# A gated attention layer and an MLP on eight cores: the output's transpose by DMA, its product moved to the end of the step

### What is the reference?

```python
# x: (16, 2048, 1024); H = 4 heads, K = V = 256, M = 64 slots
q = swish(x @ Wq); k = swish(x @ Wk); v = x @ Wv
f = log_sigmoid(x @ Wf) / 8;  s = 1 - exp(f)
for t in range(T):                       # per batch and head
    hk = hk * exp(f_t) + outer(k_t, s_t)          # K x M
    p  = softmax(q_t @ hk / 16)
    hv = hv * exp(f_t)[:, None] + outer(s_t, v_t) # M x V
    o_t = p @ hv
o  = o * rsqrt(mean(o*o) + 1e-5) * g_norm_w
x1 = layernorm(x + o @ Wo)
h  = x1 @ W1 + b1
a  = relu(h + (cos(th)*wr + sin(th)*wi) * 0.1 * wi * sin(th + 0.1*h))
y  = layernorm(x1 + a @ W2 + b2)
```

### What was edited?

The output of a unit is transposed by a DMA instead of by TensorE and a copy by VectorE. Its norm stands on VectorE behind the logits of the next step, and Wo's product at the very end of that step; the residual follows at the start of the step after. The norm of x1 is applied by ScalarE (it was GpSimd), with a small product added on GpSimd for its bias, and is one step later. The gate and value products stand ahead of the state's update products on TensorE, and the gates' cumulative product ahead of the transposes of p. The keys of units 2 and 3 are transposed by DMA as well. The loads of x come in two halves of two pieces each, and Wo in eight pieces. x1's transpose for the first MLP chunk is cut in four. In the last step, six W1 products use other PSUM banks.

```diff
-    KD = 4
+    KD = 2
...
-                e.wait_ge(S["pe_D"], updates_before(u - 3))
+                if u >= 4:
+                    e.wait_ge(S["pe_D"], updates_before(u - 3))
...
+            def out_transpose(u):
+
+                e.wait_ge(S["dv_on"], 4 * u + 4)
+                if u >= 1:
+                    e.wait_ge(S["pe_A"], u)
+                e.dma_start(out=ofm[:], in_=otm[:].rearrange("p r h f -> p (r h f)"), transpose=True
+                            ).then_inc(S["d_oT"], 16)
+
+            def store_x1(u):
+                e.wait_ge(S["ac_x1f"], u + 1)
+                e.dma_start(out=x1f_h.ap()[u * 128:(u + 1) * 128, :], in_=x1f[:]).then_inc(S["d_sxf"], 16)
+
             decay(0)
             for u in range(NU):
-                if KD <= u + 2 < NU and has_update(u + 2):
-                    key_transpose(u + 2)
+                if u >= 1:
+                    out_transpose(u - 1)
                 if u >= 2:
                     e.wait_ge(S["dv_res"], 2 * (u - 1))
                 e.dma_start(out=xres[u % 2][:], in_=x_h.ap()[u * 128:(u + 1) * 128, :]
                             ).then_inc(S["d_xres%d" % (u % 2)], 16)
+                if 2 <= u < NU - 2 and has_update(u + 2):
+                    key_transpose(u + 2)
...
+                if u < 2:
+                    key_transpose(u + 2)
+                if u == NU - 1:
+
+                    e.wait_ge(S["d_w2c"], 16 * 16)
+                    e.wait_ge(S["pe_fill"], idx[("v", NU - 1, 1)] + 1)
+                    e.wait_ge(S["d_oT"], 16 * (NU - 1))
+                    e.dma_start(out=w2[0][:], in_=w2b_h.ap()[:, 0:8, :]).then_inc(S["d_w2_0"], 16)
+                if u >= 2:
+                    store_x1(u - 2)
+                if 5 <= u < 9:
+                    i = u - 5
+                    e.wait_ge(S["d_sxb"], 16 * (i + 1))
+                    e.dma_start(out=x1t[:, :, i * 128:(i + 1) * 128], in_=x1b_h.ap()[i * 128:(i + 1) * 128, :],
+                                transpose=True).then_inc(S["d_x1t"], 16)
+            out_transpose(NU - 1)
+            store_x1(NU - 2)
...
+            def load_x(c, first, last, n):
+
+                step = (last - first) // n
+                for dc in range(first, last, step):
+                    e.dma_start(out=xc[c % 2][:, dc:dc + step], in_=xt_h.ap()[c, :, dc:dc + step]
+                                ).then_inc(S["d_x%d" % (c % 2)], 16)
...
                 e.wait_ge(S["po_rs"], u + 1)
-                if u >= 1:
-                    e.wait_ge(S["d_sxf"], 16 * u)
-                    e.wait_ge(S["d_sxb"], 16 * u)
-                e.tensor_scalar(x1f[:], x1p[:], sml[:, 41:42], sml[:, 45:46], ALU.subtract, ALU.mult
-                                ).then_inc(S["po_x1f"], 1)
-                e.wait_ge(S["po_x1f"], u + 1)
+                e.tensor_scalar(sml[:, 46:47], sml[:, 41:42], sml[:, 45:46], -1.0, ALU.mult, ALU.mult
+                                ).then_inc(S["po_nm"], 1)
+
+            def store_x1b(u):
+                e.wait_ge(S["ac_x1f"], u + 1)
                 e.dma_start(out=x1b_h.ap()[u * 128:(u + 1) * 128, :], in_=x1f[:]).then_inc(S["d_sxb"], 16)
...
-                e.wait_ge(S["dv_Z"], u + 1)
-                e.tensor_tensor(sml[:, 36:40], sml[:, 4:8], sml[:, 4:8], ALU.mult).then_inc(S["po_zz"], 1)
-                e.wait_ge(S["po_zz"], 2 * u + 1)
-                e.tensor_scalar(sml[:, 8:12], sml[:, 36:40], 256.0 * EPS, 0.0, ALU.mult, ALU.add).then_inc(S["po_zz"], 1)
-                if u + 1 < NU:
-                    gate_P(u + 1)
...
+                    e.wait_ge(S["dv_hv"], n + 1)
+                    e.wait_ge(S["d_ebc%d" % (u % 2)], 16 * eb_uses[u])
+                    e.tensor_tensor(hvb[(u + 1) % 2][:], hvt[:], ebc[u % 2][:].rearrange("p (r a) -> p r a", a=1)
+                                    .broadcast_to([128, 2, 256]), ALU.mult).then_inc(S["po_hvb"], 1)
+                e.wait_ge(S["dv_Z"], u + 1)
+                e.tensor_tensor(sml[:, 36:40], sml[:, 4:8], sml[:, 4:8], ALU.mult).then_inc(S["po_zz"], 1)
+                e.wait_ge(S["po_zz"], 2 * u + 1)
+                e.tensor_scalar(sml[:, 8:12], sml[:, 36:40], 256.0 * EPS, 0.0, ALU.mult, ALU.add).then_inc(S["po_zz"], 1)
+                if u >= 2:
+                    x1_stats(u - 2)
+                    x1_norm(u - 2)
+                if u + 1 < NU:
+                    gate_P(u + 1)
+                if u % 4 == 3 and u // 4 + 2 < NC:
+                    load_x(u // 4 + 2, 4, 8, 2)
...
+                if u >= 2:
+                    store_x1b(u - 2)
                 if u % 4 == 2 and u // 4 + 2 < NC:
...
-                    load_x(u // 4 + 2)
...
+                    load_x(u // 4 + 2, 0, 4, 2)
...
-                        e.wait_ge(S["d_x%d" % (c % 2)], 16 * (c // 2 + 1))
+                        e.wait_ge(S["d_x%d" % (c % 2)], 16 + 64 * (c // 2))
...
-            def out_transpose(u):
-                e.wait_ge(S["dv_on"], 4 * u + 4)
-                for i in range(8):
-                    k = tr(psb[2][:, i * 128:(i + 1) * 128], otm[:, i // 4, i // 2 % 2, (i % 2) * 128:(i % 2) * 128 + 128],
-                           i == 0, i == 7)
-                k.then_inc(S["pe_oT"], 1)
-
             def out_product(u):
-                e.wait_ge(S["dv_oTe"], u + 1)
+                e.wait_ge(S["d_oT"], 16 * (u + 1))
                 if u == 0:
-                    e.wait_ge(S["d_wo"], 16)
+                    e.wait_ge(S["d_wo"], 16 * 8)
...
                 if u < KD:
-                    if u >= 2:
-                        e.wait_ge(S["dv_res"], 2 * (u - 1))
...
                 k.then_inc(S["pe_L"], 1)
+                product(m[0])
+                if u + 1 == NU:
+                    e.wait_ge(S["dv_res"], 2 * (u - 1))
+                product(m[1])
...
-                        e.wait_ge(S["dv_res"], 2 * (u - 1))
+                        e.wait_ge(S["dv_res"], 2 * (u - 1) - 1)
...
+                    if u >= 2:
+                        e.wait_ge(S["dv_res"], 2 * (u - 1))
...
                     k.then_inc(S["pe_D"], 1)
-                product(m[0])
-                product(m[1])
-                if u >= 1:
-                    out_transpose(u - 1)
-                if f[1] is not None:
-                    product(f[1])
+                product(f[1])
+                if u + 1 < NU:
+                    if u >= 1:
+                        e.wait_ge(S["dv_on"], 4 * u)
+                    gates(u + 1)
 
                 e.wait_ge(S["dv_p2"], u + 1)
...
                 k.then_inc(S["pe_T"], 1)
-                if u >= 1:
-                    if has_update(u):
-                        e.wait_ge(S["dv_hv"], updates_before(u) + 1)
-                    out_product(u - 1)
-                if u + 1 < NU:
-                    gates(u + 1)
+                product(f[2])
 
                 e.wait_ge(S["dv_PP"], u + 1)
...
-                product(f[2])
+                if f[3] is not None:
+                    product(f[3])
 
                 if u + 1 < NU:
                     e.wait_ge(S["ac_enb"], u + 2)
+                if u >= 1:
+                    e.wait_ge(S["dv_on"], 4 * u)
...
                     k.then_inc(S["pe_O"], 1)
-                if f[3] is not None:
-                    product(f[3])
                 if m[2] is not None:
                     product(m[2])
-            for f in range(18, 22):
+
+                if u >= 1:
+                    if has_update(u):
+                        e.wait_ge(S["dv_hkT"], updates_before(u) + 1)
+                        e.wait_ge(S["dv_hv"], updates_before(u) + 1)
+                    elif u + 1 < NU:
+                        e.wait_ge(S["dv_res"], 2 * (u - 1))
+                    else:
+                        e.wait_ge(S["dv_u"], w1_no(0, 13) + 1)
+                    out_product(u - 1)
+            for f in range(18, 26):
                 product(("w1", 0, f))
-            out_transpose(NU - 1)
-            for f in range(22, 25):
-                product(("w1", 0, f))
+            e.wait_ge(S["dv_res"], 2 * (NU - 1))
             out_product(NU - 1)
...
-            def evict_oT(u):
-                v.wait_ge(S["pe_oT"], u + 1)
-                v.tensor_copy(ofm[:].rearrange("p a t -> p (a t)"), psb[2][:]).then_inc(S["dv_oTe"], 1)
...
-                if u >= 4:
-                    normalise_out(u - 1)
+                if u >= 2:
+                    residual(u - 2, 0)
+                    residual(u - 2, 1)
...
-                if 1 <= u < 4:
-                    normalise_out(u - 1)
                 for it in tails[1]:
                     w1_tail(*it[1:])
+                if u >= 1:
+                    normalise_out(u - 1)
+                v.wait_ge(S["ac_e1"], u + 1)
+                v.tensor_tensor(p2[:].rearrange("p (h m) -> p h m", h=4), e1[:],
+                                eb[u % 2][:].rearrange("p (h m) -> p h m", h=4), ALU.mult).then_inc(S["dv_p2"], 1)
                 if upd:
...
-                v.wait_ge(S["ac_e1"], u + 1)
```

(134 more changed lines are left out.)

### What does the profiler show before the change?

How to read it: one execution, slowest core, us unless ns; L and a number is a source line. 1 busy time by engine, 2 the same in 40 slices (tenths; PEclk the granted TensorE clock), 3 DMA queues, 4 the chain that set the end, 5 groups by cost and what they waited for, 6 DMA issues and landing times.

```text
span 1526.0 us, 25321 instructions; the slowest of 8 cores (1517.5 to 1526.0 us)
## 1 busy us (share of the span) xinstructions
PE 1482.5 (97%) x8240; PEld 713.5 (47%) x8240; DVE 691.4 (45%) x1357; ACT 565.0 (37%) x1095; POOL 519.2 (34%) x817
## 2 busy tenths in 40 slices
PE   5999998999999999999999999999999999999997
PEld 2454554555555554444444444444444444444443
DVE  0155443444454446662562552543642642733632
ACT  1565555555655555630230330320320421411310
POOL 2056665665666666642202202103102102003012
PEclk9999999999999999999999999999999999999998
DMA  9936769655757578797003013022021031031001
GB/s 151 150 78 122 127 123 124 153 112 129 131 120 140 113 128 144 159 234 231 27 6 120 15 36 103 0 68 71 1 70 69 1 84 55 1 97 70 15 28 56
DMA packets 105549, 139.63 MB, mean 92 GB/s; under 512 B 72878, under 2 KB 77004, under 8 KB 103500
## 3 DMA queue, kind: packets, MB, share of 16 engines
q1 hardware_dynamic: 92748, 95.54, 24.7%
q0 software_dynamic: 12672, 42.47, 17.1%
HBM read 114.89 MB, written 50.36 MB: 108 GB/s over the span
## 4 chain that ended last, share of the span: by engine, by line
PE 88%; DVE 3%; DMA 3%; issue 2%; POOL 1%; SPq 1%; ACT 1%; DVEq 0%; POOLq 0%; ACTq 0%
PE ps L497 28%; PE ps L678 26%; PE ps L472 12%; PE ps L517 7%; PE ps L488 5%; PE ps L662 2%; DMA xc<-xt 2%; PE ps L480 1%; PE ps L455 1%; DVE otm L735 1%; PE ps L624 1%; PE ps L670 1%; SPq L273 1%; PE ps L502 1%; PE ps L540 1%
## 5 line engine op out<-in xcount | busy, mean ns | idle before, releaser
L497 PE MATMUL ps<-x1t,w 128*128 128x512 bf16 x2048 | 446.1, 379 | 1.5 <-DVE uu L720 1.4
L497 PEld LDWEIGHTS ps<-x1t,w 128*128 128x128 bf16 x2048 | 199.5, 98 | 240.9 <-issue 2.8
L917 ACT ACTIVATE sn<-ps,fwork 128x512 bf16<-128x512 f32 x256 | 175.8, 687 | 250.8 <-PE ps L497 236.7
L720 DVE SCALAR_TENSOR_TENSOR uu<-sn,fwork,ps 128x512 bf16<-128x512 bf16 x256 | 190.9, 746 | 121.3 <-ACT sn L917 121.3
L435 POOL TENSOR_TENSOR small<-small 128x1 f32<-128x1 f32 x31 | 6.0, 193 | 645.1 <-DVE yp L841 645.1
L678 PE MATMUL ps<-w,acl 128*128 128x512 bf16 x928 | 205.0, 379 | 0.0
L678 PE MATMUL ps<-w,ach 128*128 128x512 bf16 x928 | 205.0, 379 | 0.0
L1021 ACT ACTIVATE junky<-yp 128x1024 bf16<-128x1024 f32 x31 | 32.8, 1057 | 406.3 <-DVE yp L841 393.4
L841 DVE SCALAR_TENSOR_TENSOR yp<-ps,xr 128x512 f32<-128x512 f32 x64 | 41.7, 689 | 257.1 <-PE ps L678 229.1
L678 PEld LDWEIGHTS ps<-w,ach 128*128 128x128 bf16 x928 | 90.9, 98 | 109.4
L678 PEld LDWEIGHTS ps<-w,acl 128*128 128x128 bf16 x928 | 90.8, 98 | 109.5
(11 more groups left out here) (130 smaller groups left out, 1578.1 us busy)
## 6 DMA issues: line engine op xcount, KB each, us to landing
xres<-x SPq DMA_DIRECT2D x32, 512.0 KB, 8.8
x1f_scr<-x1f SPq DMA_DIRECT2D x32, 512.0 KB, 3.8
xr<-x1f_scr SPq DMA_DIRECT2D x32, 512.0 KB, 3.4
y<-yp SPq DMA_DIRECT2D x31, 512.0 KB, 3.3
xc<-xt POOLq DMA_DIRECT2D x8, 1024.0 KB, 9.7
x1b_scr<-x1f POOLq DMA_DIRECT2D x32, 256.0 KB, 6.7
w2b_scr<-w POOLq DMA_DIRECT2D x16, 512.0 KB, 9.2
w<-w POOLq DMA_DIRECT2D x16, 512.0 KB, 13.0
```

Source lines behind the costliest of these rows:

```text
L497: k = mm(out[:], w1[f // 8][:, f % 8, dc, :], x1t[:, dc, :], start=dc == 0, stop=dc == 7)
L720: v.scalar_tensor_tensor(uu[m % 2][:], sn[m % 2][:], CC[:, f:f + 1], ps[bank[n]][:], ALU.mult, ALU.add).then_inc(S["dv_u"], 1)
L917: act(sn[m % 2][:], src[:], AF.Sin, scale=0.1, bias=BS[:, f:f + 1]).then_inc(S["ac_fill"], 1)
```

### What were the times without the change?

| | before |
|---|---|
| median of 3 runs | 1531.36 us (1528.2 to 1817.48) |
| the profiled execution: its own time | 1527.64 us |
| its span, slowest core | 1526.0 us |
| spans of the 8 cores | 1517.5 to 1526.0 us |
| TensorE's waits over the span, for hkb, otm, uu (two places), lg, ofm | 4.5, 3.0, 2.4 and 1.4, 1.8, 0.8 us |
| Wo's product, 16 matmuls, in the step from 431.68 us | 3.62 us |
| DMA engines' busy share by stretches of 2 us, 442 to 450 us | 0.95, 1.12, 1.10, 1.03 |
| the same, 452 to 460 us | 0.23, 0.12, 0.00, 0.00 |
| TensorE busy | 1482.5 us, 97% |
| VectorE, ScalarE, GpSimd busy | 691.4, 565.0, 519.2 us |

### Did it help?

Slower: a run takes 1.7% more time than it did.

The changed kernel took 1555.96 us in the median (1554.74 to 1707.82, 4 runs) against 1530.51 us (4 runs of the kernel before); the ratio is 1.0169, interval 1.0146 to 1.0192. The changed kernel's profiled execution spans 1553.2 us on core 3, the slowest, where the kernel before had 1526.0 us on core 5. 1555.96 us lies above the predicted range (1503 to 1531 us).

A forecast was written before the change was run, and what follows sets the result against it. TensorE's work was taken to bound 60 to 700 us, other engines mattering only where they hold it up. Gains 14.4 + 0.9 + 3.8 + 3 less 5 make 17 us off 1531: about 1514 us, range 1503 to 1531.

The forecast's parts named there:

- x's loads priced as nearly free: Steps with x or W2's cast in flight run slightly late: 5 us lost, ScalarE's later evictions included.
- The removed transposes: Eight transposes of otm per step leave TensorE: 0.45 us a step, 14.4 us over 32 steps.
- The DMA transposes land in time: Each step's added output transpose mostly lands in six to seven us, in time for Wo's product at the step's end.
- The other waits: TensorE's waits: otm and ofm vanish, 3.8 us; half of hkb and lg may come back, about 3 us.
- The strongest way to the slower side: Transpose delayed in SyncE's queue or full DMA stretch; Wo's product 1.5 us late in 30 steps, 45 us; about 1554 us.

### Why was the prediction wrong?

**The step that failed: x's loads priced as nearly free.** The prediction allowed 5 us for steps with a piece of x or W2 in flight and for late evictions, and meant by it a late product with Wo. For the key products, which read x itself, it had no wait at all, and it did not look at where the second half of x's chunk is issued. The change puts it in GpSimd's queue behind the x1 statistics and the gate's product, in the last step before the chunk is read: 1.4 to 6.4 us before the reading step begins, where a quarter chunk takes 6.9 us to land, and before the change the whole chunk was issued 14 to 17 us ahead. TensorE waited 33.2 us for x on the slowest core, 2.11 to 8.56 us at each of six chunk borders and 1.0 us at the start, and the eight matmuls after each of the six ran at 1.2 GHz (3.24 to 3.57 us instead of 1.89). The six chunk steps grew by 40.6 us together. This is the main cause of the outcome: with x's chunk loaded whole one step earlier and all else of the change kept, the ratio to before is 0.9943 and not 1.0169, some 35 us less. The kernel before with nothing but the late halves waits 29.1 us for x; in its profile two cores ran 150 us at a lower clock, and the other six took 1560 us in the median, 38 us more than the median core before.

**The removed transposes: right.** The prediction took 0.45 us a step, 14.4 us over 32 steps, for eight transposes that leave TensorE. Undisturbed steps went from 18.46 to 18.01 us.

**The DMA transposes land in time: right for the steps, but not for the last unit.** The output's land in 3.7 us in the median, below the six to seven that were assumed. In the last unit one takes 9.6 us: 4.36 us of wait and 2.38 us of half clock behind it, 6.7 us that the prediction did not have.

**The other waits: about right in sum.** Half of TensorE's waits for hkb and lg was expected back, 3 us. Both went nearly whole, and the unit whose wait for hkb was 4.52 us gave back 6.6 us, since half clock had followed it; five of the eight cores had no such wait. The waits for otm and ofm, 3.8 us, left with the transposes, most of them before unit 4, where the start is 3.0 us shorter. Two small ones came that the prediction did not have: 3.4 us for wmk and 1.7 us for p, both VectorE's.

**The strongest way to the slower side: near in time, wrong in cause.** It gave 1554 us, and 1556 was measured, but by Wo's product starting 1.5 us late in 30 steps. That product waited three times, 5.5 us in all. The number agreed by chance: its 45 us were to come from Wo's product, and 40.6 us came from six waits for x.

**What the rest of the change is worth.** With x's chunk issued early and all else of the change kept, the ratio is 0.9973 with the chunk in four pieces and 0.9943 with it whole: 0.3 to 0.6% faster, against 1.1% predicted. The DMA transposes do not keep all that they free. With x whole and early they land in 7.1 us in the median on the slowest core, and TensorE waits 12.6 us for them instead of 5.5; 4.38 us of this stands behind a chunk of x, and 7.5 us in the last three units, where no x is loaded. With the output back on TensorE and x whole and early the ratio is 0.9986. So of the 13 to 15 us of TensorE's time that the DMA transposes free, 3 to 7 us remain with x whole and 0 to 2 us with x in pieces. Why the transposes land later in steps without a load of x is not shown, and the other parts of the change were not run alone.

### What carries over to other kernels?

When a load is cut or moved, find its new place in the issuing engine's queue and count from there to the first reader; compare that with the measured landing time under load, and do it at the rare borders (here one step in four) as well as in the common step. Price a wait of TensorE with the half clock that may follow it: 1.4 to 1.7 us on the eight matmuls behind each wait for x here. Moving work from a full engine to the DMA engines can bring less than its time on that engine: here 0.50 us a step was freed, 13 to 15 us in all, and at most 7 us were seen. The load of x issued late starved the key products (33.2 us); issued early it made the output's transposes land later in the steps that shared it (6.9 to 10.1 us).

### What did the hardware show beyond what was expected?

- After a wait of 2.11 us for x the next eight matmuls took 3.38 us, at half clock; after waits of 4.36 and 4.38 us for the transposed output, sixteen took 6.00 and 5.21 us, where 3.62 is usual. With the loss behind it a short wait cost up to 1.7 times itself. It need not: after waits of 1.83 and 2.26 us sixteen took 3.61 us.
- The same load of x, early, was better in one piece than in four: 1523.27 against 1529.12 us.
- Two cores of the kernel before with late halves ran for 150 us at a granted clock of 0.81, their steps 20% longer (22.19 against 18.46 us), and then returned to full clock in the same stage.
